# Orders at three stage borders of a four-stage transformer kernel: the first attention's opening, one vector of shifts, and when sixteen tiles' statistics are taken

## The chip, the cores and the metric

One Trainium2 chip, one of its cores. The metric is device microseconds (us) of one execution. The kernel before takes 948.0 us, the median of three runs (947.61 to 949.62). Its one profiled execution took 945.79 us, of which 943.8 us lie between its first and its last instruction. The engines are called PE (TensorE, matrix products; PEld is its weight load), DVE (VectorE), ACT (ScalarE), POOL (GpSimd) and SP (SyncE, which here only issues DMAs).

## The reference, cut to what matters

The input x has 4 x 1024 rows of 256 numbers. Four stages follow each other, each with a layer norm in front and a residual sum behind:

```python
x = x + xattn0(layernorm(x), ctx)   # 16 heads of 64, 77 keys a batch, two masks, softmax
x = x + ffn0(layernorm(x))          # base + shared + routed low-rank experts, the top 2 of 6
x = x + xattn1(layernorm(x), ctx)   # 16 heads of 16, 77 keys a batch, mask, softmax
x = x + ffn1(layernorm(x))          # weights and activations quantised in blocks of 16; silu(gate) * up, down

def layernorm(x):
    m, v = mean(x, -1), var(x, -1)
    return (x - m) / sqrt(v + 1e-5)
```

So each stage needs, for every row, the mean and the variance of what the stage before has left.

## The kernel before, in words

All of x stays on the chip as X, 32 tiles (t) of 128 rows, 8 tiles a batch. The stages are called a (first attention), b (first feed-forward network), c (second attention) and d (second feed-forward network). Each is a block in which every engine has its own list of instructions in program order; engines wait for one another on semaphores. Between blocks all engines meet.

The **statistics** of a tile are one bn_stats on DVE into `stats`. `fold_stats` (L180) turns those of a range of tiles into mean and variance with seven short DVE instructions, and `root` (L197) takes the reciprocal root on POOL. There are two such rounds for stage c: `FIRST_C`, tiles 0 to 15, and `REST_C`, tiles 16 to 31.

**Stage a** folds the keys into the query weights once per batch (M, 6 groups of products, `m_product`) and the values into the output weights (VO, 5 groups, `vo_product`). Each group goes PE, then ACT (its high half, `m_highs`, `vo_highs`), then DVE (its low half, `m_lows`, `vo_lows`). M and VO of batch 0 are made in the opening. A software pipeline of steps t = -1, 0, 1, ... runs straight-line, without a loop, on all engines: in step t, PE does the transposes of the probabilities of tile t-2, the scores of tile t in three groups, the transposes of the normalised tile t+1, then the M and VO groups that fall into that step (`vo_groups`, L270), and the product of tile t-2 with VO. For batch 0 the VO groups are 0 in step -1, then 1 and 2, then 3 and 4. The second group of scores waits from step 1 on until all VO groups issued so far have their low half (L503), since VO groups of later batches use that bank of PSUM; VO groups of batch 0 use other banks. On DVE, `front(t)` (L681) normalises tile t into xn. The order before step -1 is: statistics of batch 0, masks, the six `m_lows`; step -1 then begins with `front(0)`.

**Stage b** begins with the vector `shift` = -mean x rstd of tiles 0 to 23 on DVE (L1207); ACT normalises with it (L1050). Work goes in pairs of tiles (k = 0 to 15). At its end PE makes, per pair, two transposes (L999) and the product with the experts' second weights (L1011) into one of three banks; DVE adds the bank to X (`ranks`, L1197), then takes the statistics of the pair (`statistics`, L1203) for k below 12, that is of tiles 0 to 23. The product of pair k waits until `ranks(k - 3)` has emptied its bank. At k = 8 the round `FIRST_C` is folded.

**Stage c** is a pipeline over tiles, where PE, ACT and POOL run most steps in a hardware loop of two steps a pass. On DVE steps -2 to 3 are straight-line and steps 4 to 27 a loop; on POOL steps up to 1 are straight-line. In step t DVE does the masked scores of tile t (L1740), the low half of tile t-2's output (L1731), parts of the quantisation of one unit of the last stage's weights per two steps (L1769 to L1793), `front(t + 2)` (xn, L205), the minima (L1749), the low half of the next queries (L1722), the division by the sums (L1754, L1758), the residual of tile t-2 (L1764) and its statistics (L1766). The minima go to POOL (subtraction, L1459), from there to ACT (exponentials, L1656), from there to PE (transposes of the probabilities, L1552), in PE's next step. In steps 0 and 1 DVE also takes the statistics of tiles 24 to 27 and 28 to 31 (L1834), and in step 1 it folds `REST_C`; POOL takes the root after its step 1, and `front(4)` waits for it.

**Stage d** is not touched. SP issues all DMAs; none is near the change.

## Time and profile before

| what | value |
|---|---|
| median of the runs | 948.0 us (947.61 to 949.62) |
| the profiled execution, and its span | 945.79 us, 943.8 us |
| PE busy | 881.8 us, 93% of the span |
| DVE busy | 739.0 us, 78% |
| ACT busy | 562.6 us, 60% |
| POOL busy | 422.9 us, 45% |
| mean granted clock of PE | 0.984 of 2.4 GHz |

In a timeline a row is one instruction or several alike in a row (x4), with its start and how long they took together; the brackets give the idle time of that engine before it and which instruction ended it. Ends of matmuls are modelled. In the trace, stage a runs to about 350 us, b to 440, c to 690 and d to the end.

### The profile page before, as it was taken

How to read it: one execution, taken by the hardware profiler on the slowest of the kernel's cores; microseconds unless marked ns; L12 is line 12 of the kernel's file. 1: busy time of each engine (PE TensorE's matmuls, PEld its weight loads, DVE VectorE, ACT ScalarE, POOL GpSimd, SP SyncE). 2: the span in 40 equal slices, each digit the busy share in tenths (PEclk: the TensorE clock that was granted, in tenths of full speed). 3: DMA queues.
4: the chain of work that ended last, by engine and by line, in shares of the span. 5: the costliest groups of instructions: out<-in, count | busy, mean ns of one | idle time of the engine just before them, and what ended most of it. 6: DMA issues, size and time to landing. Idle time of an engine off the chain costs nothing. (4 is left out here: it accounts for less than half of the span.)

```text
span 943.8 us, 19483 instructions
## 1 busy us (share of the span) xinstructions
PE 881.8 (93%) x6022; PEld 814.8 (86%) x6022; DVE 739.0 (78%) x1668; ACT 562.6 (60%) x1921; POOL 422.9 (45%) x353
## 2 busy tenths in 40 slices
PE   7889999999999979977899999999967999999996
PEld 5789899999999968866799999999956888888896
DVE  3678787778677752587888888888858999999996
ACT  3587788788788855521456555655544555455442
POOL 4243353434223346311555555555634545545542
PEclk9999999999999999998999999999979999999999
DMA  9400100100000003100000000000000000000001
GB/s 295 136 1 2 28 1 2 28 1 2 23 1 2 1 21 123 12 3 1 1 0 0 0 0 0 0 0 1 1 4 1 18 17 17 17 22 17 17 24 34
DMA packets 28425, 20.56 MB, mean 22 GB/s; under 512 B 15005, under 2 KB 27214, under 8 KB 28238
## 3 DMA queue, kind: packets, MB, share of 16 engines
q1 hardware_dynamic: 28366, 19.83, 7.1%
q8 instruction: 31, 0.51, 0.2%
q14 instruction: 28, 0.23, 0.1%
HBM read 15.24 MB, written 4.19 MB: 21 GB/s over the span
## 5 line engine op out<-in xcount | busy, mean ns | idle before, releaser
L607 ACT ACTIVATE sx<-sx,mn 128x77 f32<-128x77 f32 x512 | 176.4, 354 | 14.7 <-DVE mn L724 14.7
L418 POOL TENSOR_TENSOR sx<-sx,rs 128x1232 f32<-128x1232 f32 x32 | 72.1, 2253 | 114.8 <-DVE rs L731 114.8
L607 ACT ACTIVATION_READ_ACCUMULATOR sx<-sx,mn 128x1 f32 x512 | 99.5, 194 | 0.0
L1656 ACT ACTIVATE c_sx<-c_sx,factor 128x1232 f32<-128x1232 f32 x32 | 42.5, 1327 | 91.9 <-POOL c_sx L1459 91.9
L1377 POOL TENSOR_TENSOR q_out<-q_grid,q_scale 128x960 f32<-128x960 f32 (+2 forms) x37 | 59.5, 1609 | 82.1 <-DVE q_grid L1364 82.1
L126 PE MATMUL d_ps_g<-wff_high,xqT_high 128*128 128x512 f32 (+1 forms) x192 | 76.5, 399 | 9.9 <-DVE xqT_low L1891 9.7
L534 PE MATMUL a_ps_y<-VO_high,pT_high 128*128 128x256 f32 x320 | 82.7, 297 | 0.3 <-ACT pT_high L597 0.2
L1330 POOL TENSOR_TENSOR q_v<-q_in,q_inv 128x960 f32<-128x960 f32 (+2 forms) x37 | 59.5, 1607 | 43.2 <-DVE q_inv L1323 43.2
L1459 POOL TENSOR_TENSOR c_sx<-c_sx,c_mn 128x1232 f32<-128x1232 f32 x32 | 72.1, 2252 | 13.9 <-DVE c_mn L1749 13.9
L534 PE MATMUL a_ps_y<-VO_low,pT_high 128*128 128x256 f32 x320 | 78.3, 283 | 0.0
L1565 PE MATMUL c_ps_o<-VB,work 128*128 (+4 forms) x640 | 74.7, 273 | 0.7 <-DVE c_onT_low L1731 0.7
L1565 PEld LDWEIGHTS c_ps_o<-VB,work 128*128 128x128 f32 (+1 forms) x640 | 73.9, 192 | 1.3 <-issue 1.0
L128 PE MATMUL d_ps_g<-wff_high,xqT_low 128*128 128x512 f32 (+1 forms) x192 | 72.7, 379 | 0.0
L127 PE MATMUL d_ps_g<-wff_low,xqT_high 128*128 128x512 f32 (+1 forms) x192 | 72.7, 379 | 0.0
L126 PE MATMUL a_ps_s<-M_high,xnT_high 128*128 128x462 f32 (+1 forms) x192 | 70.1, 365 | 1.1 <-DVE VO_low L665 1.1
L127 PE MATMUL a_ps_s<-M_low,xnT_high 128*128 128x462 f32 (+1 forms) x192 | 67.1, 350 | 0.0
L128 PE MATMUL a_ps_s<-M_high,xnT_low 128*128 128x462 f32 (+1 forms) x192 | 67.1, 350 | 0.0
L597 ACT ACTIVATE pT_high<-a_ps_p 128x512 fp32r<-128x512 f32 (+2 forms) x128 | 45.0, 437 | 31.5 <-PE a_ps_p L518 31.0
L534 PEld LDWEIGHTS a_ps_y<-VO_high,pT_high 128*128 128x128 f32 x320 | 61.3, 192 | 1.4 <-DVE X L736 0.4
L534 PEld LDWEIGHTS a_ps_y<-VO_low,pT_high 128*128 128x128 f32 x320 | 61.4, 192 | 0.4
L701 DVE TENSOR_TENSOR pT_low<-a_ps_p,pT_high 128x512 fp32r<-128x512 f32 (+2 forms) x128 | 56.1, 481 | 5.3 <-ACT pT_high L597 4.5
L712 DVE SCALAR_TENSOR_TENSOR sx<-a_ps_s,bias_a 128x462 f32<-128x462 f32 (+1 forms) x96 | 54.6, 578 | 7.2 <-PE a_ps_s L128 6.9
(235 smaller groups left out, 2701.5 us busy)
## 6 DMA issues: line engine op xcount, KB each, us to landing
X<-in_x SPq DMA_DIRECT2D x4, 1024.0 KB, 9.2
out<-X SPq DMA_DIRECT2D x32, 128.0 KB, 1.7
wnat<-in_ffn SPq DMA_DIRECT2D x1, 2112.0 KB, 10.3
mask<-in_mask_a SPq DMA_DIRECT2D x4, 308.0 KB, 5.7
mask<-in_mask_c SPq DMA_DIRECT2D x4, 308.0 KB, 6.8
X<-in_L_WkT SPq DMA_DIRECT2D x2, 512.0 KB, 5.5
X<-in_L_WvT SPq DMA_DIRECT2D x2, 512.0 KB, 9.7
work<-in_L_Wq SPq DMA_DIRECT2D x1, 1024.0 KB, 9.5
```

The lines of the kernel that those rows point to most:

```text
L126: nc.tensor.matmul(out, lh, rh, start=first, stop=False, **kw)
L127: nc.tensor.matmul(out, lh, rl, start=False, stop=False, **kw)
L128: return nc.tensor.matmul(out, ll, rh, start=False, stop=last, **kw)
L418: nc.gpsimd.tensor_tensor(by_head(sx[:, t % 2, :]), by_head(sx[:, t % 2, :]), rs[:].unsqueeze(2).to_broadcast([P, H, NK]), ALU.mult).then_ ...
L534: mm = nc.tensor.matmul(ps_y[:, 0:D], left[0:KROWS[c], c, :], right[0:KROWS[c], c, slot, :], start=(part == 0 and c == 0 and n == 0), stop ...
L607: op = nc.scalar.activation(s, s, ACT.Exp, bias=mn[:, k:k + 1], scale=-1.0, accum_out=sm[:, k:k + 1])
L701: op = nc.vector.tensor_tensor(low, ps, high, ALU.subtract)
L712: nc.vector.scalar_tensor_tensor(out=by_head(sx[:, t % 2, h0 * NK:h1 * NK]), in0=by_head(bank_cols(ps_s, h0, h1)), scalar=-1.0, in1=bias_a ...
L1330: nc.gpsimd.tensor_tensor(blocks(span(i, v[u][:])), blocks(span(i, qin[u][:])), spread(span(i, inv[u][:])), ALU.mult).then_inc(v_done, 1)
L1377: nc.gpsimd.tensor_tensor(blocks(span(i, qout[u][:, HALF:])), blocks(span(i, grid[:])), spread(span(i, scale[u][:])), ALU.mult).then_inc(q ...
L1459: nc.gpsimd.tensor_tensor(by_head(sx[:, u, :]), by_head(sx[:, u, :]), mn[:].unsqueeze(2).to_broadcast([P, H, NK]), ALU.subtract).then_inc( ...
L1565: mm = nc.tensor.matmul(ps_o[:, h0 * VW:(h1 + 1) * VW], pT[0:KROWS[c], c, :], VB[0:KROWS[c], c, b, 0:(h1 + 1 - h0) * VW], start=(c == 0), ...
```

## The change

Six edits at the borders of the stages:

1. In stage a the VO groups of batch 0 are spread 0 and 1, then 2 and 3, then 4 (before: 0, then 1 and 2, then 3 and 4).
2. The wait in front of the second group of scores begins at tile 4 (before: tile 1).
3. `front(0)` stands between the third and the fourth of the six `m_lows` (before: after all six).
4. `shift` of tiles 0 to 23 is computed at the end of stage a's last DVE step (before: as the first instruction of stage b).
5. Stage b takes the statistics of tiles 0 to 15 alone (before: 0 to 23).
6. Stage c takes those of tiles 16 to 31, two tiles in each of the steps 0 to 7 (before: tiles 24 to 31, four in each of the steps 0 and 1). The fold of `REST_C` moves from step 1 to step 7, its root on POOL from after step 1 to after step 9, and the wait for it from `front(4)` to `front` of tile 16 and of all later ones. For this the straight-line steps reach to step 13 on DVE (before: 3) and to step 9 on POOL (before: 1).

```diff
--- before.py
+++ after.py
@@ -57,6 +57,7 @@
 GU = 2 * F // P
 EPS = 1e-5
 EARLY = 4
+SPREAD = 8
 MASKED_A = -(2.0 ** 100)
 MASKED_C = -1.5 * 2.0 ** 29
 ROUND = 2.0 ** 22
@@ -175,7 +176,7 @@
         ld_ctx, ld_src, ld_q, ld_o, ld_bo, ld_b = (sem(n) for n in ("ld_ctx", "ld_src", "ld_q", "ld_o", "ld_bo", "ld_b"))
         KV_PARTS = 2
         ld_kv = [sem(f"ld_kv{n}") for n in range(2 * KV_PARTS)]
-        consts_done, stats_a = sem("consts_done"), sem("stats_a")
+        consts_done, stats_a, shift_b = sem("consts_done"), sem("stats_a"), sem("shift_b")
 
         def fold_stats(dve, sems, n, tiles):
 
@@ -270,7 +271,7 @@
             def vo_groups(t):
 
                 if t < 2:
-                    first = [(0, n) for n in ([0], [1, 2], [3, 4])[t + 1]]
+                    first = [(0, n) for n in ([0, 1], [2, 3], [4])[t + 1]]
                 else:
                     first = []
                 later_b = [(t // TB + 1, t % TB - VO_LAG)] if 0 <= t < (B - 1) * TB and t % TB >= VO_LAG else []
@@ -499,7 +500,7 @@
                         if t >= 1:
                             pe.wait_ge(masked, NG * t)
                         for g, (h0, h1) in enumerate(HEADS):
-                            if g == 1 and t >= 1:
+                            if g == 1 and t > VO_LAG:
                                 pe.wait_ge(vo_out, vo_issued(t))
                             o = bank_cols(ps_s, h0, h1)
                             for c in range(DC):
@@ -675,9 +676,6 @@
                     dve.wait_ge(src_done, 1)
                     masks(0, 0)
                     masks(0, 1)
-                    for n in range(NM):
-                        m_lows(0, n)
-
                     def front(t):
                         if t >= 1:
                             dve.wait_ge(xT_done, t)
@@ -685,6 +683,11 @@
                             if t == a:
                                 dve.wait_ge(folds["a0"][2], n + 1)
                         normalise(t).then_inc(xn_ready, 1)
+
+                    for n in range(NM):
+                        if n == NM // 2:
+                            front(0)
+                        m_lows(0, n)
 
                     def low_x(t):
                         dve.wait_ge(xT_out, t + 1)
@@ -742,7 +745,7 @@
                     def step(t):
                         if valid(t - 3):
                             residual(t - 3)
-                        if valid(t + 1):
+                        if valid(t + 1) and t >= 0:
                             front(t + 1)
                         if valid(t - 3):
                             statistics(t - 3)
@@ -768,6 +771,10 @@
                             m_lows(b, n)
                         for b, n in vo_groups(t):
                             vo_lows(b, n)
+                        if t == T + 2:
+                            dve.wait_ge(folds["b"][2], 1)
+                            nc.vector.scalar_tensor_tensor(out=shift[:, MOST], in0=mean[:, MOST], scalar=-1.0, in1=rstd[:, MOST],
+                                                           op0=ALU.mult, op1=ALU.mult).then_inc(shift_b, 1)
                         b, r = t // TB + 1, t % TB
                         if t >= 0 and b < B and r in (2, 6):
                             masks(b, r // 4)
@@ -828,8 +835,8 @@
             UP_AT = PAIR
             EARLY_UPS = PAIR - UP_AT
             rstd_done = folds["b"][2]
-            ld_k, ld_c, ld_vb, ones_b, vb_ready, vn_out, stats_b, shift_b = (
-                sem(n) for n in ("ld_k", "ld_c", "ld_vb", "ones_b", "vb_ready", "vn_out", "b_stats_done", "shift_b"))
+            ld_k, ld_c, ld_vb, ones_b, vb_ready, vn_out, stats_b = (
+                sem(n) for n in ("ld_k", "ld_c", "ld_vb", "ones_b", "vb_ready", "vn_out", "b_stats_done"))
             xn_ready, xT_done, xT_out, b_done, x_done, hl_out = (
                 sem("b_" + n) for n in ("xn_ready", "xT_done", "xT_out", "b_done", "x_done", "hl_out"))
             route, exp_in, exp_done, scaled = (sem("b_" + n) for n in ("route", "exp_in", "exp_done", "scaled"))
@@ -1203,9 +1210,6 @@
                             op = nc.vector.bn_stats(stats[:, t, :], X[:, t, :])
                         op.then_inc(stats_b, 1)
 
-                    dve.wait_ge(rstd_done, 1)
-                    nc.vector.scalar_tensor_tensor(out=shift[:, MOST], in0=mean[:, MOST], scalar=-1.0, in1=rstd[:, MOST],
-                                                   op0=ALU.mult, op1=ALU.mult).then_inc(shift_b, 1)
                     fold_stats(dve, folds["b"], 1, REST)
                     for j in range(PAIR):
                         if j > UP_AT:
@@ -1239,7 +1243,7 @@
                     for k in range(PAIR):
                         if k >= 3:
                             ranks(k)
-                        if 2 * k < MOST.stop:
+                        if 2 * k < FIRST_C.stop:
                             statistics(k)
                         if 2 * k == FIRST_C.stop:
                             dve.wait_ge(stats_b, k)
@@ -1489,10 +1493,10 @@
                             if u == 1 and valid(k - 1, UNITS):
                                 low_weights(k - 1)
 
-                        for t in range(-2, 2):
+                        for t in range(-2, SPREAD + 2):
                             step(t, t % 2, t // 2)
                         root(pool, folds["c"], 1, REST_C)
-                        with pool.Fori(1, T // 2 - 2) as k:
+                        with pool.Fori(SPREAD // 2 + 1, T // 2 - 2) as k:
                             for u in range(2):
                                 step(2 * k + u, u, k)
                         for t in range(T - 4, T):
@@ -1708,7 +1712,7 @@
                     @block.vector
                     def _(dve):
                         def front(t):
-                            if is_tile(t, EARLY):
+                            if not isinstance(t, int) or t >= REST_C.start:
                                 dve.wait_ge(rstd_done, 2)
                             if later(t):
                                 dve.wait_ge(xT_done, t)
@@ -1829,12 +1833,12 @@
                                 reciprocals(dve, -2, 0)
                             if valid(t - 2):
                                 residual(t - 2)
-                            if is_tile(t, 0) or is_tile(t, 1):
-                                for k in range(REST.start + t * G, REST.start + (t + 1) * G):
-                                    op = nc.vector.bn_stats(stats[:, k, :], X[:, k, :])
+                            if isinstance(t, int) and 0 <= t < SPREAD:
+                                for n in (REST_C.start + 2 * t, REST_C.start + 2 * t + 1):
+                                    op = nc.vector.bn_stats(stats[:, n, :], X[:, n, :])
                                 op.then_inc(stats_b, 1)
-                            if is_tile(t, 1):
-                                dve.wait_ge(stats_b, MOST.stop // 2 + 2)
+                            if is_tile(t, SPREAD - 1):
+                                dve.wait_ge(stats_b, FIRST_C.stop // 2 + SPREAD)
                                 fold_stats(dve, folds["c"], 1, REST_C)
                             if is_tile(t, T - 4):
                                 dve.wait_ge(stats_done, MOST.stop)
@@ -1845,9 +1849,9 @@
 
                         dve.wait_ge(rstd_done, 1)
                         dve.wait_ge(ld_w, 16)
-                        for t in range(-2, EARLY):
+                        for t in range(-2, REST_C.start - 2):
                             step(t, t % 2, t // 2)
-                        with dve.Fori(EARLY // 2, T // 2 - 2) as k:
+                        with dve.Fori(REST_C.start // 2 - 1, T // 2 - 2) as k:
                             for u in range(2):
                                 step(2 * k + u, u, k)
                         for t in range(T - 4, T + 2):
```

## Rows read from the trace of the kernel before

**Rows 1.** Windows view: stretch, length, busy PE, PEld, DVE, ACT, POOL; granted clock; DMA

```profile
442.00:450.00 8.00, 5.90 (x24) 5.02 (x25) 3.20 (x9) 1.22 (x4) 0.82 (x2) 0.57 0.00 1
500.00:540.00 40.00, 40.00 (x334) 39.19 (x333) 34.16 (x81) 24.27 (x59) 20.55 (x19) 1.00 0.00 0
```

**Rows 2.** Timeline, opening, PE: start, us, instruction, idle before it

```profile
31.81 0.41 PE L493 MATMUL a_ps_x<-ident,xn 128*128 128x128 f32 x2 [2.62 <-DVE xn L205]
32.06 1.46 PE L477 MATMUL a_ps_p<-WoT,BDv 128*128 128x256 f32 x6
33.17 0.56 PE L126 MATMUL a_ps_s<-M_high,xnT_high 128*128 128x462 f32 x1
...
43.22 0.47 PE L126 MATMUL a_ps_s<-M_high,xnT_high 128*128 128x462 f32 x1 [1.07 <-DVE VO_low L665]
...
52.06 1.28 PE L518 MATMUL a_ps_p<-ident,sx 128*128 128x128 f32 x10 [2.43 <-DVE VO_low L665]
```

**Rows 3.** Timeline, start of the second attention, PE

```profile
465.28 2.41 PE L1565 MATMUL c_ps_o<-VB,work 128*128 x20 [0.73 <-DVE c_onT_low L1731]
...
471.71 1.09 PE L1552 MATMUL c_ps_p<-ident,c_sx 128*128 128x128 f32 x8 [0.24 <-ACT c_sx L1656]
```

**Rows 4.** Timeline, opening, DVE

```profile
28.51 1.81 DVE L660 TENSOR_TENSOR M_low<-a_ps_s,M_high 128x462 fp32r<-128x462 f32 x3 [0.56 <-ACT M_high L573]
30.24 1.43 DVE L205 TENSOR_SCALAR xn<-X,mean,rstd 128x256 f32<-128x256 f32 x1
```

**Rows 5.** Timeline, second attention, later passes of the loop, DVE

```profile
499.61 0.42 DVE L1764 TENSOR_TENSOR X<-X,c_ps_y 128x256 f32 x1 [0.24 <-PE c_ps_y L128]
...
500.51 1.55 DVE L1740 SCALAR_TENSOR_TENSOR c_sx<-c_ps_s,bias_c 128x462 f32<-128x462 f32 x3
...
503.33 0.41 DVE L205 TENSOR_SCALAR xn<-X,mean,rstd 128x256 f32 x1
...
508.43 1.57 DVE L1740 SCALAR_TENSOR_TENSOR c_sx<-c_ps_s,bias_c 128x462 f32<-128x462 f32 x3 [0.31 <-PE c_ps_s L128]
```

**Rows 6.** Timeline, opening, ACT

```profile
45.85 0.38 ACT L588 ACTIVATE xnT_high<-a_ps_x 128x256 fp32r<-128x256 f32 x1 [0.86 <-PE a_ps_x L493]
...
49.83 1.17 ACT L578 ACTIVATE VO_high<-a_ps_p 128x256 fp32r<-128x256 f32 x4
```

**Rows 7.** Timeline, border before the first feed-forward network, ACT

```profile
351.00 2.08 ACT L1050 ACTIVATE xn<-X,shift,rstd 128x256 f32<-128x256 f32 x4 [5.99 <-DVE shift L1207]
```

**Rows 8.** Timeline, start of the second attention, DVE

```profile
460.45 1.39 DVE L1834 BATCH_NORM_STATS2 stats<-X 128x6 f32<-128x256 f32 x4
...
462.87 1.57 DVE L1740 SCALAR_TENSOR_TENSOR c_sx<-c_ps_s,bias_c 128x462 f32<-128x462 f32 x3
...
469.00 0.41 DVE L1764 TENSOR_TENSOR X<-X,c_ps_y 128x256 f32<-128x256 f32 x1
...
469.79 1.67 DVE L1740 SCALAR_TENSOR_TENSOR c_sx<-c_ps_s,bias_c 128x462 f32<-128x462 f32 x3
```

**Rows 9.** Timeline, end of the first feed-forward network, PE

```profile
415.35 0.38 PE L999 MATMUL b_ps_x<-ident,hl 128*113 128x128 f32 x2
...
416.44 0.38 PE L999 MATMUL b_ps_x<-ident,hl 128*113 128x128 f32 x2
...
433.86 0.38 PE L999 MATMUL b_ps_x<-ident,hl 128*113 128x128 f32 x2
...
438.66 1.10 PE L1011 MATMUL b_ps_d<-work,hT 113*128 113x256 f32 x4 [0.27 <-DVE X L1197]
```

**Rows 10.** Timeline, second attention, first pass of the loop, DVE and below it PE

```profile
488.33 0.65 DVE L205 TENSOR_SCALAR xn<-X,mean,rstd 128x256 f32 x1 [0.20 <-issue]
...
494.25 1.09 PE L1552 MATMUL c_ps_p<-ident,c_sx 128*128 128x128 f32 x8 [0.31 <-ACT c_sx L1656]
```

**Rows 11.** Timeline, the same passes, POOL

```profile
503.44 0.77 POOL L1470 TENSOR_TENSOR c_WvT<-c_WkT,c_WoT 128x256 f32<-128x256 f32 x1 [3.22 <-DVE c_WkT L1793]
...
511.26 0.73 POOL L1456 TENSOR_TENSOR X<-X,crow 128x256 f32 x1 [3.15 <-DVE xn L205]
```

## The prediction

> **What bounds the kernel now.** I read the page first: PE is busy for 93% of the span, so a change is worth what it takes from the idle of PE, or what it adds to it. The windows view then tells where that idle is. In the middle of the second attention PE is busy for all of 40 us [rows 1]; the change gains nothing there and can only lose. So I read the timelines of the borders engine by engine and looked at the bracket behind a PE row, which names what PE waited for. In the opening there are three such brackets, 2.62 us for the first xn and 1.07 and 2.43 us for low halves of VO [rows 2]; in the second attention's first steps PE waits 0.73 us for a low half from DVE and 0.24 us for exponentials [rows 3]. The reader is to see that each of these names DVE, or an engine fed by DVE, while DVE is occupied with something that nobody waits for yet.
>
> **The opening.** The first xn runs at 30.24, behind all M_low, and takes 1.43 us, against 0.41 in a later tile [rows 4, 5]. DVE stands idle for 0.56 us ahead of the fourth M_low [rows 4]; the moved xn of 0.41 fits there and delays nothing. PE is then not held at 31.81 but goes on when its M products end, 31.81 - 2.62 = 29.2. It transposes (0.25, from 31.81 to 32.06) and makes VO groups 0 and 1 in place of 0 alone: 6 products took 33.17 - 32.06 = 1.1 us, so about 13 take 2.4 to 2.6 [rows 2]. The first scores start at about 31.95 instead of 33.17: 1.2 us sooner, with half of the next step's VO work already done. With edit 2 the second tile's scores run through without the 1.07. What holds PE next is what held it at 52.06, the last low half of VO, now of group 4 alone. Its chain runs over ACT: exponentials, the high half of xn, a high half of M, exponentials, the high halves of VO. In it ACT starts 1.2 sooner, loses most of the 0.86 that it waited at 45.85 for PE (I take 0.8), and at the end has two high halves to make, not the four that took 1.17, which with the shorter trail on DVE I put at 0.7 [rows 6]. Together 2.7 us. Bounds: not under 1.2, the start of the scores alone, and not over 1.2 + 0.86 + 1.17 = 3.2. PE's wait at 52.06 gets longer by this (about 4 us in place of 2.43), since its work is done sooner; that is no loss. **-2.7**
>
> **The shift vector.** At the border ACT's first normalisation waits for shift [rows 7]. Computed ahead of the meeting of the engines, it takes its 0.1 to 0.2 us there instead of behind. Bounds 0 and 0.3; I take 0.1. **-0.1**
>
> **The end of the first feed-forward network.** Eight bn_stats leave DVE; four took 1.39 us [rows 8], so 2.8 us go. DVE sets the pace there: PE's last product waits for a bank that DVE empties [rows 9]. But PE is late next. One pair costs it 416.44 - 415.35 = 1.09 us. From the transposes at 433.86 there are three such pairs before the last product: 433.86 + 3.27 = 437.13, instead of 438.66: 1.5 us [rows 9]. The bounds are 0 and the 2.8 of DVE. The fold and the root of tiles 0 to 15 come no later than before. **-1.5**
>
> **The start of the second attention.** In step 1, DVE spent from 460.45 to 462.87 on four bn_stats and the fold before it came to the next scores [rows 8]. Two bn_stats take 0.7, so it comes to them 1.7 us sooner, and front(4) no longer waits for the root. PE's 0.73 and 0.24 go [rows 3]; these 0.97 are the lower end, the 1.7 the upper. As every later link to PE (minima, subtraction, exponentials) hangs on these scores, I take the upper end. **-1.7**
>
> **The spread statistics.** They cost something again, and here I go against the slack that the busy shares suggest (DVE 34.16 of 40 us, [rows 1]). The chain from DVE's scores over POOL and ACT to PE's next transposes of probabilities has no room: where DVE's xn was late by 0.20 of idle and took 0.65 instead of 0.41, PE waited 0.31 at 494.25, a few us on [rows 5, 10]. So lateness on DVE ahead of the minima is PE's lateness. In the steps 0 to 7 two bn_stats (0.67) stand in front of the scores. Straight-line code gives a part back: from residual to scores it is 469.79 - 469.00 = 0.79, in the loop 500.51 - 499.61 = 0.90 [rows 5, 8]. In steps whose successor began with the loop's jump, 0.31 of idle ahead of the scores goes too [rows 5], and these I put at nothing. In the others up to 0.56 is left; the chain passes a value from ACT on its way, so I take half, 0.28. Delays in neighbouring steps don't add, because tile t's probabilities are wanted one step later: three steps (2, 4, 6) count, 0.8 us. Bounds: 0, and 8 x 0.67 = 5.4. **+0.8**
>
> The fold now falls into step 7, in full swing: 462.87 - 460.45 less the four bn_stats is 1.0 us, all of it ahead of scores [rows 8]; between 0 and 1.1, and I take it whole. **+1.0** The root (POOL, after step 9) meets 3.15 us in which POOL waited for the next xn [rows 11]; queued behind it are the bias of tile 12 and the subtraction of tile 10, which that gap covers. No DMA is issued elsewhere than before, and SP's queue is passed by nothing. The added wait in front of xn from tile 16 on is met long before; I put its issue at nothing, at most some hundredths a step.
>
> **The sum.** -2.7 - 0.1 - 1.5 - 1.7 + 0.8 + 1.0 = -4.2 us. Against the profiled execution of 945.79 (span 943.8) this gives 941.6. That execution lies 0.2% under the median of the runs, 948.0, against which the forecast is put: 943.8 us. PE is saturated or waits on its own chains behind each border, so a border's gain stays to the end.
>
> **Rivals.**
> *The spread statistics are hidden*: straight-line code pays for them and the fold falls into a gap. Then 1.8 us less, 942.0. For it: DVE's 15% idle in [rows 1]; against it: [rows 10].
> *The clock.* From 442 to 450 PE was granted 0.57 on average, that is mostly the lower of 1.2 and 2.4 GHz, after a border with much idle; 5.90 us of work there would take 5.90 x 0.57 = 3.4 at full clock [rows 1]. The change packs PE's work ahead of that border more densely; if the drop stays away, about 2.4 us more go, 941.4; if it comes once more at another border, 946.2.
> *The opening gives it back*: another link than the VO halves holds PE at 52.06, say POOL's normalisation of the first probabilities. Then some 0.2 are left of the 2.7: 946.3. Against it: the bracket names VO_low alone [rows 2].
> *The port.* In the loop xn starts at 503.33, and POOL's rescaling of a weight unit at 503.44, 0.11 later [rows 5, 11]. In the first pass xn was later, took 0.65, and minima and PE behind it were late by about 0.46 from start to start (0.31 of it modelled idle) [rows 10]. The new wait in front of xn stands just there. If it costs xn the race in the seven passes of the new loop: 7 x 0.46 = +3.2, 947.0. If the delayed DVE loses it in all 14 pairs of steps: +6.4, 950.2, slower than before; it decides from ten pairs on (4.2 / 0.46 = 9). Against it: all other passes I looked at had xn at 0.41, and straight-line fronts have no register work ahead of them.
> The Trainium skill (SBUF — State Buffer, Who interferes with whom) says that a VectorE instruction in a two-port mode and a GpSimd instruction lock each other out for a whole instruction, whichever starts first; by it xn would wait for up to the 0.77 of POOL's row, and 14 such pairs would cost up to 10.8 us, an estimate that ends at 954.6. The trace agrees that it lengthens xn, by 0.24 in the one case shown.
>
> **How the numbers follow.** Chances: forecast 0.43, statistics hidden 0.18, clock better 0.11 and worse 0.05, opening 0.09, port in seven pairs 0.09, in 14 pairs 0.05. The range of 940.5 to 947.0 holds all but the last, the outer half of the port's seven pairs and the scatter beyond the best two: eight in ten. A measurement of this kernel can tell about 0.2% (1.9 us) from no change. Faster than 946.1 are the first three and a share of those around 946: 0.80; slower than 949.9 most of the last: 0.04; between them 0.16.
>
> **What would show it.** Right: the first transposes of xn at about 29.2, no bracket at the second tile's scores, the first transposes of probabilities near 49.4; up to the border at 350 the clocks of both traces 2.7 apart; the last up product of the first feed-forward network 1.5 closer to its predecessors; PE idle of some 0.3 in steps 3, 5 and 7 of the second attention and about 1 behind step 7, before L1552, with ACT as releaser. Wrong: xn of 0.6 and more in the second attention's loop; PE brackets in every step of 0 to 13; a third stretch with granted clock 0.5; or a start of the first scores that moves while 52.06 does not.

## The result and the profile after

The changed kernel takes 946.32 us, the median of ten runs (942.27 to 948.51); ten runs of the kernel before beside it have 948.15 (947.17 to 951.66). The ratio is 0.9962, 95% interval 0.9944 to 0.9981: 3.6 us faster, 1.8 to 5.3. Its ten runs lie in two groups, four at 942.3 to 943.1 us and six at 946.1 to 948.5 with a lower mean clock (0.969 to 0.973 against 0.975 to 0.980), so that the medians differ by 1.8 us, the means by 3.1 and the ratio by 3.6. Forecast were 943.8 us (range 940.5 to 947.0) and a gain of 4.2. The sign and the range hold; the sum came about with several terms wrong.

The two profiled executions alone would tell the opposite: 947.54 us after, 945.79 before. So the clock has to be read first. From the page of the changed kernel, busy time by engine and the granted clock in 40 slices:

```profile
PE 891.4 (94%) x6022; PEld 824.7 (87%) x6022; DVE 737.4 (78%) x1668; ACT 563.2 (60%) x1921; POOL 422.0 (45%) x353
...
PEclk9989999999999998998999999999959999999999
```

PE is busy for 9.6 us longer than before with the same products: it ran longer at the lower of its two clock levels. The timeline of PE after (start, us, instruction, in brackets the idle time before it and its releaser), from the opening to the start of the last stage:

```profile
29.44 0.38 PE L494 MATMUL a_ps_x<-ident,xn 128*128 128x128 f32 x2
29.66 3.19 PE L478 MATMUL a_ps_p<-WoT,BDv 128*128 128x256 f32 x14
32.50 0.56 PE L127 MATMUL a_ps_s<-M_high,xnT_high 128*128 128x462 f32 x1
...
50.17 2.37 PE L519 MATMUL a_ps_p<-ident,sx 128*128 128x128 f32 x10 [4.26 <-DVE VO_low L666]
...
510.28 2.42 PE L1569 MATMUL c_ps_o<-VB,work 128*128 x20 [0.60 <-DVE c_onT_low L1735]
...
703.50 0.79 PE L127 MATMUL d_ps_g<-wff_high,xqT_high 128*128 128x512 f32 x1 [2.08 <-DVE xqT_low L1895]
```

Against [rows 2]: the wait of 2.62 us ahead of the first transposes is gone, the scores start 0.67 sooner, the second tile's 1.07 is gone, and the first transposes of probabilities start at 50.17 in place of 52.06. But the wait ahead of them has grown from 2.43 to 4.26 us, and the same ten transposes take 2.37 us in place of 1.28. The windows view (columns as in [rows 1]; the clock is the third number from the end) says why:

```profile
40.00:48.00 8.00, 5.90 (x34) 5.03 (x32) 6.28 (x15) 7.33 (x39) 3.50 (x4) 1.00 0.00 1
48.00:56.00 8.00, 5.83 (x21) 5.38 (x22) 3.57 (x9) 5.48 (x27) 1.81 (x4) 0.57 0.00 0
...
506.00:512.00 6.00, 5.36 (x46) 4.88 (x44) 5.86 (x21) 4.01 (x9) 1.32 (x2) 1.00 0.00 0
512.00:517.00 5.00, 5.00 (x28) 4.84 (x28) 3.33 (x10) 1.32 (x1) 2.83 (x2) 0.66 0.00 0
...
684.00:688.00 4.00, 3.59 (x17) 3.19 (x17) 2.67 (x9) 2.26 (x4) 2.03 (x3) 0.50 0.00 0
688.00:692.00 4.00, 4.00 (x20) 3.62 (x18) 1.92 (x6) 2.24 (x6) 1.10 (x2) 0.50 0.02 4
```

The granted clock falls to 1.2 GHz (the half clock, as it is called below) in the wait of the opening, and again behind the wait at 510.28. In the border ahead of the last stage, which holds no edit, it falls some 8 us sooner than in the profiled execution of before, whose windows read:

```profile
684.00:688.00 4.00, 2.28 (x18) 1.64 (x17) 2.44 (x8) 3.17 (x5) 1.92 (x3) 1.00 0.00 0
688.00:692.00 4.00, 3.28 (x28) 2.89 (x27) 3.00 (x10) 1.23 (x4) 1.24 (x2) 1.00 0.02 4
692.00:700.00 8.00, 3.35 (x13) 2.10 (x12) 4.66 (x16) 3.77 (x10) 2.93 (x5) 0.50 0.04 9
```

By the table below this costs the profiled execution of after 2.9 us up to the first gate product (H), of which 1.6 come back behind it (I). Kernels with all six edits have either value of H (28.91 in e5, which differs from the changed kernel in the fold alone), so the edits do not set it.

On DVE (timeline), the moved pieces:

```profile
28.27 0.41 DVE L206 TENSOR_SCALAR xn<-X,mean,rstd 128x256 f32<-128x256 f32 x1
...
349.70 0.17 DVE L776 SCALAR_TENSOR_TENSOR shift<-mean,rstd 128x24 f32<-128x24 f32 x1
...
506.10 0.74 DVE L1838 BATCH_NORM_STATS2 stats<-X 128x6 f32<-128x256 f32 x2
506.87 0.19 DVE L187 TENSOR_TENSOR fold<-stats 128x16 f32<-128x16 f32 x1
...
507.87 1.57 DVE L1744 SCALAR_TENSOR_TENSOR c_sx<-c_ps_s,bias_c 128x462 f32<-128x462 f32 x3
```

The fold holds the scores of step 8 up for 507.87 - 506.87 = 1.0 us. ACT's first normalisation at the border of [rows 7] starts at 350.18, now released by the meeting of the engines and no longer by shift. POOL's root, at 523.68 behind its step 9, in a gap as in [rows 11], takes 2.92 us and holds nothing up: from tile 13 to tile 31 the transposes take 132.4 us, before 132.7. The xn of the later loop, from the lines view:

```profile
L206 DVE TENSOR_SCALAR xn<-X,mean,rstd x20: 405/407/412, 518.9 to 658.2; 128x256 f32 x14, 128x256 f32<-128x256 f32 x6
```

Shortest, median and longest of 20 lie within 7 ns: no pass has the 0.65 of [rows 10].

The table gives, for each profiled execution, the time between starts of PE rows. Line numbers are those of before; the labels are those of the experiments.

- A: from the span's start to the first transposes of probabilities; B: on to the last ones of the first attention; C: on to the first transposes of the feed-forward network.
- D: from its first L999 to the last up product.
- E, F and G: in the second attention, between the transposes of xn of tiles 0 and 4, 4 and 9, and 9 and 13.
- H: from those of tile 31 to the first gate product; I: from there to the span's end.

| kernel | A | B | C | D | E | F | G | H | I |
|---|---|---|---|---|---|---|---|---|---|
| before | 52.06 | 290.79 | 9.30 | 26.92 | 29.30 | 37.91 | 29.52 | 29.28 | 243.79 |
| after | 50.17 | 293.35 | 7.80 | 26.30 | 28.23 | 37.47 | 32.10 | 32.19 | 242.20 |
| e1_opening | 50.15 | 292.99 | 7.99 | 26.92 | 30.26 | 37.43 | 29.50 | 32.17 | 242.83 |
| e2_stats | 52.07 | 290.83 | 9.55 | 25.72 | 27.64 | 37.45 | 32.14 | 32.21 | 242.14 |
| e3_fill_open | 52.23 | 290.82 | 9.00 | 26.29 | 28.22 | 37.44 | 32.12 | 32.06 | 242.24 |
| e4_fold_split | 49.01 | 292.31 | 7.81 | 25.36 | 27.46 | 37.44 | 30.83 | 32.17 | 241.82 |
| e5_fold_late | 50.49 | 293.16 | 7.83 | 25.39 | 27.50 | 37.43 | 29.69 | 28.91 | 243.19 |
| e6_fill_9 | 49.41 | 290.66 | 9.06 | 25.36 | 28.77 | 37.45 | 30.57 | 32.19 | 242.49 |
| e7_tail_twice | 48.86 | 292.38 | 9.34 | 26.91 | 29.58 | 37.47 | 32.07 | 32.18 | 241.96 |
| e8_best | 50.29 | 290.76 | 9.25 | 25.70 | 27.61 | 37.45 | 29.69 | 32.19 | 241.74 |
| e9_stats_twice | 49.78 | 292.33 | 7.82 | 25.36 | 27.46 | 38.86 | 30.24 | 32.18 | 241.90 |
| e10_vo_back | 50.84 | 290.68 | 9.34 | 25.78 | 27.66 | 37.46 | 29.63 | 32.18 | 241.72 |
| e11_no_opening | 52.02 | 290.71 | 9.32 | 25.73 | 27.63 | 37.43 | 29.65 | 32.18 | 241.77 |
| e12_border_fill | 49.13 | 292.44 | 7.82 | 25.36 | 27.47 | 37.42 | 29.65 | 28.87 | 241.63 |

Read it by columns: a column takes few values, and a kernel's edits tell which. H, which no edit but the last experiment's touches, is about 32.2 in eleven of fourteen executions; the profile of before, from which the forecast was worked out, is one of the other three. Between C and D, where there is no edit either, a further stretch takes 59.1 to 60.9 us, 59.59 in before and 60.92 in after. The 1.3 lost there and the 1.3 left of H and I together are more than the 1.75 us by which the profile of after is the longer one.

### The profile page after: what moved, and what is told of

Same layout as the page of the kernel before. It is cut to its first block and busy times, and to the rows that moved or that the text cites. A ratio compares the mean times of both kernels' runs of the same rounds, so it can differ in the third digit from the quotient of the medians.

```text
span 945.7 us, 19314 instructions
## 1 busy us (share of the span) xinstructions
PE 891.4 (94%) x6022; PEld 824.7 (87%) x6022; DVE 737.4 (78%) x1668; ACT 563.2 (60%) x1921; POOL 422.0 (45%) x353
## 5 line engine op out<-in xcount | busy, mean ns | idle before, releaser
L1569 PE MATMUL c_ps_o<-VB,work 128*128 (+4 forms) x640 | 77.0, 278 | 0.6 <-DVE c_onT_low L1735 0.6
L1569 PEld LDWEIGHTS c_ps_o<-VB,work 128*128 128x128 f32 (+1 forms) x640 | 76.2, 197 | 1.3 <-issue 0.9
L598 ACT ACTIVATE pT_high<-a_ps_p 128x512 fp32r<-128x512 f32 (+2 forms) x128 | 45.0, 438 | 32.2 <-PE a_ps_p L519 31.6
```

The source lines that it names most:

```text
L1569: mm = nc.tensor.matmul(ps_o[:, h0 * VW:(h1 + 1) * VW], pT[0:KROWS[c], c, :], VB[0:KROWS[c], c, b, 0:(h1 + 1 - h0) * VW], start=(c == 0), ...
```

## The experiments

Ratios are to runs of the kernel before on the same chip, in five rounds, with the 95% interval; in us, a hundredth of a per cent is 0.095.

**One part alone.** Edits 1 to 3 alone (the main lines):

```diff
-([0], [1, 2], [3, 4])[t + 1]
+([0, 1], [2, 3], [4])[t + 1]
-if g == 1 and t >= 1:
+if g == 1 and t > VO_LAG:
+if n == NM // 2:
+    front(0)
```

> Only the orders of the opening are changed (edits 1 to 3), everything behind it is the kernel before. Theory: the start of the scores and the first transposes of the probabilities come sooner by what the changed kernel's trace shows (the latter 1.9 us), but PE then waits about 4.3 us in front of them, in one piece, and its granted clock falls to 0.5 behind that wait; what the half clock costs (5.7 us at 0.5, about 2.6 us of full-clock work) is more than the gain, so this part alone makes nothing faster: 947 to 949 us against the 948.1 of before. Rival (as the prediction had it): the wait costs nothing, and the part is worth its 2.7 us: 945.4.

Ratio 0.9993 (0.9979 to 1.0007). The 2.7 us of the prediction (0.9971) lie outside the interval. Column A is 1.9 shorter, B 2.2 longer and C 1.3 shorter: 1.0 in all.

Edits 5 and 6 alone, that is `if 2 * k < FIRST_C.stop`, two bn_stats in each of the steps 0 to 7, the fold in step 7, and the longer straight-line code that this needs:

> Only the statistics are moved (edits 5 and 6). Theory: -0.6 at the end of the first feed-forward network, -1.7 at the start of the second attention, 0 for the spread bn_stats, and +1.0 to +2.6 for the fold in step 7: -1.3 to +0.3 us, 946.8 to 948.4. If instead the moved statistics are what makes the changed kernel faster (its opening gives all back), the part alone has the whole difference: -1.8 us or more, 946.3 or less.

Ratio 0.9965 (0.9950 to 0.9980), 3.3 us: more than the theory gave, and as much as the whole change, as the second case of the expectation has it. Against the profile of before D is 1.2 shorter, E 1.7, F 0.5, and G 2.6 longer: together 0.7 to 0.8, below the interval (1.9 to 4.7). With G as in e6 below, without the clock's fall, it would be 2.3.

**Is it the wait that costs the clock?** Products that nobody reads are put into PE's wait of the opening, behind VO group 4:

```diff
+if t == 1:
+    for n in range(FILL):     # 18, then 9
+        nc.tensor.matmul(ps_y[:, 0:D], Wq[:, n % 4, 0:P], WoT[:, n % 4, :], start=True, stop=True)
```

> The changed kernel with 18 products added that nobody reads, on PE behind VO group 4, in the wait of 4.3 us ahead of the first transposes of probabilities; they write to a bank that the first product overwrites. At about 0.2 us each they take 3.6 us. Theory (the wait lets the clock fall): the granted clock stays at 1.0 from 40 to 60 us, the last transposes of probabilities of the first attention come some 2.6 us sooner than in the changed kernel, and the kernel takes about 943.7 us against its 946.3. Rival (the clock falls for a reason that lies elsewhere, or falls later instead): the clock is as low as before in the sum over the first 60 us or some tens of us later, and the time is within 1 us of the changed kernel's 946.3.

> The changed kernel with the added products in the opening's wait halved, 9 instead of 18: those took 7.93 us in all, 3.3 us longer than the wait, so that the first transposes of probabilities came late by that, and the time came out 2 us above the changed kernel's. Nine take about 4.0 us and end ahead of the low half of VO. Theory (the wait itself lets the clock fall): the clock stays at 1.0 from 40 to 60 us, the transposes stay where they are in the changed kernel (19.2 us or so behind the first xn's transposes plus 1.5), and the kernel takes 943.7 us against 946.3. Rival (the clock then falls at another place, as the budget of the chip has it): the sum of the half-clock time over the first attention and its border at 350 us stays, and the time is within 1 us of 946.3.

Each product shows as two instructions, 36 in 7.93 us: 18 were too many and ended 3.3 us after the wait (A is 52.23, though the transposes of the first xn came 1.27 sooner than in the changed kernel). Ratio 0.9991 (0.9972 to 1.0010). With nine, the timeline of PE and the windows show:

```profile
49.41 1.28 PE L520 MATMUL a_ps_p<-ident,sx 128*128 128x128 f32 x10 [0.35 <-DVE VO_low L670]
...
506.38 2.42 PE L1573 MATMUL c_ps_o<-VB,work 128*128 x20 [0.59 <-DVE c_onT_low L1739]
```

```profile
48.00:56.00 8.00, 7.65 (x51) 6.95 (x51) 6.37 (x15) 5.96 (x27) 2.22 (x3) 1.00 0.01 2
...
338.00:348.00 10.00, 6.53 (x40) 6.05 (x40) 3.37 (x9) 1.42 (x5) 6.18 (x3) 0.83 0.00 0
...
512.00:516.00 4.00, 4.00 (x38) 3.89 (x37) 3.41 (x8) 3.01 (x11) 2.04 (x3) 1.00 0.00 0
```

The theory holds for the place: with the wait filled the clock stays at 1.0, and B is 290.66, as in every kernel without the half clock there. The rival holds in part: the clock then falls near the end of the stage, at 342 us, and C is 9.06, not 7.8. Of the 2.7 us won in B against the changed kernel, 1.3 come back in C. What is left can't be seen in time: ratio 0.9957 (0.9939 to 0.9975) against 0.9962. That a budget of the chip is behind the second fall, as the rival words it, no run shows. By the second row the same bracket as in the changed kernel, 0.59 us behind the fold, stood here too, and the clock did not fall behind it: G is 30.57, that is 1.05 longer than before and not 2.6.

Edit 1 undone (in the kernel of the late fold, below), so that PE has more to do ahead of the wait:

> The kernel with the late fold, with edit 1 alone undone: VO groups again 0, then 1 and 2, then 3 and 4. PE then has 1.3 us more to do in step 1 and its wait ahead of the first transposes of probabilities is shorter, about 3.2 in place of 4.3 us; the transposes come some 0.4 us later. If the length of the wait decides over the clock, as in the kernel before, where 2.43 us let it stay: no half clock from 48 to 55 us, the first attention 2.5 us shorter from the first to the last transposes of probabilities, the half clock at 342 to 347 us back (1.4 us), in the sum 0.7 us shorter than with edit 1. If 3.2 us is long enough: 0.4 us longer. Either is at the limit of what the times tell; the trace tells it.

```profile
50.84 1.28 PE L539 MATMUL a_ps_p<-ident,sx 128*128 128x128 f32 x10 [3.16 <-DVE VO_low L686]
```

The wait is 3.16 us and the clock stays (B 290.68). Ratio 0.9922 (0.9895 to 0.9950), against 0.9936 with edit 1: not to be told apart.

**The fold.** Cut into three pieces, first where DVE waits for PE anyway, ahead of the division:

```diff
+for part in range(3):
+    if is_tile(t, SPREAD + 1 + part):          # steps 9, 10, 11
+        fold_part(dve, folds["c"], 1, REST_C, part)
 if valid(t - 1):
     norm(t - 1)
```

> The changed kernel with the fold of tiles 16 to 31 cut into three pieces and put where DVE waits for PE, in front of the division by the sums in steps 9, 10 and 11 (0.42, 0.29 and 0.2 us against idle of 0.3 to 0.6), and its root on POOL two steps later. Theory (the fold in step 7 costs PE 1.0 us of waits, and 1.6 more by the half clock behind them): PE goes through 506 to 517 us in its usual 14.8 us for two steps, and the kernel is 2.6 us shorter than the changed one: 943.7. If the clock's fall there has nothing to do with the fold: 1.0 us shorter, 945.3. If the spread bn_stats rather than the fold hold PE up in this place: no difference, 946.3.

Ratio 0.9981 (0.9962 to 1.0000): near the time of the third theory, and the reason is that of none. The timelines of DVE and POOL of this kernel show what none had:

```profile
512.99 1.94 DVE L205 TENSOR_TENSOR fold<-stats 128x16 f32<-128x16 f32 x1
514.85 0.18 DVE L206 TENSOR_TENSOR fold<-stats 128x16 f32<-128x16 f32 x1
514.95 0.75 DVE L207 TENSOR_TENSOR fold<-stats 128x16 f32<-128x16 f32 x1
...
512.64 2.25 POOL L1483 TENSOR_TENSOR c_sx<-c_sx,c_mn 128x1232 f32<-128x1232 f32 x1 [0.26 <-DVE c_mn L1773]
514.85 0.80 POOL L1501 TENSOR_TENSOR wff_low<-c_WoT,wff_high 128x256 fp32r<-128x256 f32 x1
...
521.60 1.86 DVE L210 TENSOR_SCALAR mean<-fold 128x16 f32<-128x16 f32 x1
...
521.18 2.25 POOL L1483 TENSOR_TENSOR c_sx<-c_sx,c_mn 128x1232 f32<-128x1232 f32 x1 [0.73 <-DVE c_mn L1773]
```

An addition of 16 numbers a partition takes 1.94 us, from inside POOL's subtraction to its end (512.99 + 1.94 = 514.93; 512.64 + 2.25 = 514.89); the third one ends with POOL's next instruction in the same way. The first instruction of each of the other two pieces took 1.86 and 1.93, again to the end of POOL's subtraction. G is 1.14 longer than with the late fold below, and from tile 13 to tile 31 the transposes take 134.26 us in place of 132.40. The Trainium skill (SBUF — State Buffer, Who interferes with whom) says that a VectorE instruction with two inputs in SBUF contends with a GpSimd instruction that reads SBUF, and one of at most one such input outside the two-port modes does not; the first and the third addition agree with the first half. (The 1.86 is a tensor_scalar with one such input; which mode it ran in no run here shows.) So DVE's idle there is no room for such instructions. Hence the same pieces at the end of steps 8, 9 and 10, where POOL's subtraction is over and its work ends soon (its bias waited 3.98 us for xn in step 8 of the changed kernel):

> The changed kernel with the fold of tiles 16 to 31 cut into the same three pieces, now at the very end of steps 8, 9 and 10, where the two extra bn_stats stood in the steps before and where POOL has finished its subtraction; the root on POOL after its step 11. Theory (what made the pieces long ahead of the division, 1.94, 1.86 and 1.93 us for one instruction each, was POOL's subtraction running at the same time; and the spread bn_stats have shown room for 0.67 us in this place): every fold instruction takes under 0.2 us, PE has no bracket in these steps, its steps from 506 to 531 us take 14.8 us for two, and the kernel is some 2.6 us shorter than the changed one: about 943.7 us. Rival (any fold in these steps is late for the scores, whatever its place): PE waits about 0.3 to 0.4 in each of three steps, and the kernel is 1 to 1.6 us shorter: 945. If the pieces are long here too, POOL is not the reason.

```profile
509.88 0.62 POOL L1488 TENSOR_TENSOR wnat<-wnat,c_WoT 128x256 f32<-128x256 f32 x1
...
510.31 0.24 DVE L205 TENSOR_TENSOR fold<-stats 128x16 f32<-128x16 f32 x1
510.47 0.18 DVE L206 TENSOR_TENSOR fold<-stats 128x16 f32<-128x16 f32 x1
510.57 0.18 DVE L207 TENSOR_TENSOR fold<-stats 128x16 f32<-128x16 f32 x1
510.67 1.56 DVE L1764 SCALAR_TENSOR_TENSOR c_sx<-c_ps_s,bias_c 128x462 f32<-128x462 f32 x3
```

Ratio 0.9936 (0.9920 to 0.9952), 2.5 us better than the changed kernel (the two intervals just overlap), and G is 29.69: what is left of the fold and the last spread statistics there is 0.17 us. The fold's instructions take 0.16 to 0.26; the first, at 0.24, still meets the end of a POOL instruction (509.88 + 0.62 = 510.50). PE has no bracket in these steps. So the trace shows the theory, and not the rival.

Both improvements together:

> Both together: the three pieces of the fold at the end of steps 8, 9 and 10, and the nine products in the opening's wait. If both theories hold, the gains add: 946.3 - 2.6 - 2.6 = 941.1 us. If only one holds, 943.7. If the half clock comes back elsewhere as often as it is kept away, 945 or more.

Ratio 0.9935 (0.9920 to 0.9951): the fold's gain and nothing from the nine products. The gains do not add.

**The end of the first feed-forward network.** The statistics of tiles 16 to 23 are also taken where they were (`if 2 * k < MOST.stop`):

> The changed kernel that also takes the statistics of tiles 16 to 23 at the end of the first feed-forward network, as before the change (they are taken again later, and only the later ones are used). So edit 5 alone is undone in its cost. Theory of the prediction: 1.5 us longer than the changed kernel: 947.8. By the changed kernel's trace, which has the last up product 0.6 us closer to the transposes at 412 us: 0.6 us longer, 946.9. If the clock, which falls in the wait of 4.7 us in the middle of this stage, decides: no difference, 946.3.

Ratio 0.9985 (0.9975 to 0.9996), 2.2 us longer than the changed kernel (the intervals overlap by a little). D is 26.91, set by DVE as in before (26.92). Without these statistics PE sets it, and it goes by how long PE was busy at the lower clock in it: 25.4 with 3.4 us (five profiles), 25.7 to 25.8 with 4.1 to 4.3 (four), 26.3 with 5.3 (the changed kernel and e3). The prediction's 1.5 stands for the first of these; the 0.6 in the changed kernel's own profile comes with the most work at the lower clock.

**Room ahead of the scores.** Four bn_stats per step in place of two:

> The kernel with the late fold in three pieces (ratio 0.9936), in which each of the steps 0 to 7 of the second attention takes two more bn_stats, of the same tiles, into a place that nobody reads: four instead of two, 1.34 us in place of 0.67 ahead of the next scores. Theory of the prediction (no room ahead of the scores, neighbouring delays don't add): every other step is late by the added 0.67, three or four times, 2.0 to 2.7 us longer: 943.8 to 944.5 against 941.8 (0.9936 of 947.9). Theory by the traces since then (0.67 cost about nothing, so there is room of unknown size): nothing up to the room; if that is 0.7, the added half is late by 0.6 in each of eight steps, which shows as a bracket of PE and up to 5 us, and more if the clock falls behind the waits; if it is over 1.34, no difference.

```profile
473.32 1.09 PE L1577 MATMUL c_ps_p<-ident,c_sx 128*128 128x128 f32 x8 [0.60 <-ACT c_sx L1681]
...
488.94 1.09 PE L1577 MATMUL c_ps_p<-ident,c_sx 128*128 128x128 f32 x8 [0.61 <-ACT c_sx L1681]
```

PE waits 0.6 in every other step; F and G together are 2.0 longer than with the late fold, as the prediction's reasoning gave (2.0 to 2.7). In time it is more, 0.9979 (0.9966 to 0.9993) against 0.9936, some 4 us. That the clock fell behind these waits in other executions is likely; the profiled one, the fastest of its twelve runs, does not show it.

**Without the opening** (edits 1 to 3 undone, late fold kept):

> The kernel with the late fold, without the edits of the opening (1 to 3): what these are worth. Theory by the traces (first transposes of probabilities 1.9 to 2.3 us sooner, but from there to the first transposes of the feed-forward network 300.99 in place of 300.09 us, since the clock falls behind the wait): 1.0 to 1.4 us longer than with them, ratio 0.9948. Prediction: 2.7 us longer, 0.9965. If the opening gives all back, as the part alone (0.9993) leaves possible: no difference, 0.9936.

Ratio 0.9952 (0.9935 to 0.9970) against 0.9936: the opening is worth 1.5 us here, as the first theory has it. The intervals overlap.

**The border ahead of the last stage.** Eleven transposes of the identity in two waits of PE:

> The kernel with the late fold and 11 transposes of the identity added that nobody reads, in two waits of PE at the end of the second attention: 5 in the wait of 1.1 us in its step 31 and 6 in the wait of 1.3 us in its step 32 (about 0.2 us each, and they lie in the waits). The profiles so far have the half clock behind the second attention from 680 to 688 us in most executions, with 32.2 us from the last scores' transposes to the first gate product, and from 690 or 692 in two of them, with 28.9 and 29.3. Theory (PE's pauses at the end of the second attention let the clock fall, and it is this border that makes runs of one kernel differ by 3 us): the clock holds until 690 or later, about 29 us, every run near the lowest of the late fold, 939.5 us. Rival (the fall does not hang on these pauses): 32 us as often as before, and 941.8 or, with the added work in the way, more.

```profile
680.00:684.00 4.00, 3.34 (x28) 3.18 (x28) 2.36 (x8) 1.76 (x6) 0.96 (x2) 1.00 0.02 4
684.00:688.00 4.00, 2.02 (x12) 1.32 (x12) 3.15 (x10) 2.21 (x6) 1.59 (x3) 1.00 0.00 0
688.00:692.00 4.00, 0.66 (x2) 0.29 (x2) 1.89 (x7) 1.66 (x4) 1.36 (x3) 0.55 0.07 16
```

The windows show full clock to 688, and H is 28.87. That alone says little, as the late fold's own profile has 28.91; but there 243.19 follow in I, and here 241.63. From tile 31's transposes to the end (H and I) it is 270.5 us, against 272.1 with the late fold, 273.1 in before and 273.9 to 275.0 in the other eleven. Ratio 0.9906 (0.9882 to 0.9931), median 938.13 us: the fastest kernel of this study, 8.9 us under the kernel before. Against the late fold (0.9936) it is 2.8 us, with intervals that overlap. The theory's "every run near the lowest" failed: three lie at 935.7 to 936.4 (mean clock 0.987), three at 939.9 to 941.5 (0.982), so a fall somewhere is left; the profiled run is the fastest of the six.

## Why the prediction came out so, step by step

- *The opening, -2.7.* The mechanism on DVE and PE is as worked out: no wait at the first transposes, none at the second tile's scores. (The scores start at 32.50, not 31.95: the M products began 0.41 later in this execution, and VO groups 0 and 1 took 32.50 - 29.66 = 2.84, not 2.4 to 2.6. So the scores won 0.67 in place of 1.2; from them to the transposes at 50.17 another 1.22 was won, where 1.5 had been put down. The bracket there still names VO_low: no other link took over, as a rival had it.) A is 1.6 to 3.2 shorter, 2.4 in the mean of the nine executions with edits 1 to 3 and no overfilled wait. The step that failed is the sentence that PE's longer wait at 52.06 "is no loss". The clock fell in the wait of 4.26 us, and stayed where the wait was filled (e6) or 3.16 us long (e10); the third stretch at 0.5, named as a sign against the forecast, is there. In the seven of these executions without products in the wait B grew by 1.5 to 2.6, of which C gave 1.3 to 1.5 back in six; the rest, 0.7 in the mean, is the cost that the prediction put at nothing. Left in time: 0.7 (interval -0.7 to 2.0) and 1.5 in the two comparisons. This is what the rival of the clock had as "once more at another border", at 946.2, but with a chance of 0.05 and no place; its better half, that denser packing keeps the clock up, went the other way.
- *Shift, -0.1.* Where the clock is alike, C is 7.80 to 7.83 with it and 7.99 without: 0.2.
- *End of the first feed-forward network, -1.5.* D is 25.36 to 25.78 in nine profiles, 1.1 to 1.6 shorter: right, and PE is late next, as [rows 9] had it.
- *Start of the second attention, -1.7.* E is 27.46 to 27.66 in place of 29.30 in eight profiles: 1.6 to 1.8. A further 0.5 lies in the first step of F, 8.00 us in before (470.65 to 478.65) and 7.52 in the changed kernel (469.38 to 476.90). The mechanism is right; the term was about 2.2, above the upper bound of 1.7. The 0.73 and the 0.24 of [rows 3] are gone in the changed kernel (one of 0.48 at 462.59 is there, on the exponentials of tile 1). Executions with more half clock there (28.2 to 29.6) blur it.
- *Spread statistics, +0.8.* Half right. In the steps that take them, PE's shorter step is 7.45 us (from 476.90 to 484.35 and from 491.86 to 499.31 in the changed kernel) against 7.2 in the loop: 0.25 in every other step, close to the 0.28 set down, though no bracket shows it. But F is no longer than in the kernel of the opening alone (37.47 and 37.43), since that one still has the late first pass of [rows 10], 0.65 for xn and 7.71 us for that step in place of 7.2. Straight-line code removed that pass; the prediction priced it as a rival and forgot to book it as a gain. So the two cancel and the term is about 0, and rival *statistics hidden* had the right figure for this half by another cause.
- *Fold, +1.0.* The delay is 1.0 us of DVE, and 1.05 of PE where the clock stayed (e6). In the four other profiles of a whole fold in step 7 the clock fell behind the fold, and G grew by 2.6. The failed step is again the price of a wait: its length alone was counted.
- *The port.* No xn of the loop is long; the rival's place was wrong. That POOL can hold DVE up in this stage is shown by e4: 1.7 us in one instruction, but in the fold's, not in xn's.

Together, by the profiles: A -2.4, B and C with the shift in them +0.7 (mean of the seven), D -1.4, E -1.7, F -0.5, G +2.6, in all -2.7, or -4.2 where the clock stays behind the fold; the runs have -3.6 (-1.8 to -5.3). The parts alone, 0.7 and 3.3, add to about that. That the forecast of -4.2 came so near is partly luck: what it left out on the one side (the clock behind the opening, 0.7, and behind the fold, up to 1.6) was met by what it left out on the other (0.5 more at the start of the second attention, and 0.8 charged for statistics that cost nothing in the sum). By the median alone the rival with the clock once more at another border, 946.2, fits better than 943.8. How many runs have the fall behind the fold is not known, as one execution of each kernel was profiled. What stays open: why the clock falls at a given wait in one execution and not in the next, on which 1 to 3 us a place hang.

## What to carry to other kernels

Price a wait of PE by the clock behind it, too: a longer wait in place of two short ones can cost what it won. Filling it pays only where the clock does not fall at the next one instead: nothing that the runs can tell in the opening, some 3 us at the last border, where the intervals still overlap. Before small instructions are put into an engine's idle time, see what its neighbour does then; idle beside POOL's long subtraction cost 1.9 us for 16 numbers, the end of the step 0.2. One profile is one execution: compare stretches that the change can't reach before the terms are added up, and follow each to its end, as a lower clock that comes later can also last longer (H and I).

## What the runs showed of the hardware

- The same wait does not always have the same end. A bracket of 0.60 us in the running second attention was followed by the half clock and one of 0.59 was not; the wait of 2.27 us ahead of the first attention's last transposes of probabilities was followed by it in e6 (at 342 us) and not in the changed kernel (window 338 to 348 at 1.00).
- The half clock moved rather than went: in all seven profiles without it at 48 to 56 us it stands at 341 to 348, and of the seven with it there only e7 has it at 343 to 347 too.
- Mean granted clock and time go together within one kernel: the twelve runs of e9 have 0.978 at 941.9 and 942.3 us, 0.975 at 944.1 and 945.0, and 0.973 at 944.7 to 947.8.
- A DVE instruction of 0.2 us took 1.94 beside one of POOL, to within 0.04 us of the other's end.
